# Causal attention in two softmax passes: from group by group in nine steps to one stream of items, the second pass 22 items behind the first

**Profiler page.** The page is one execution under the profiler, slowest core; times in us unless marked ns, Lnnn a source line. Parts: engine busy times, 40 slices in busy tenths (PEclk is TensorE's granted clock), DMA queues, the critical chain, the costliest instruction groups (busy, mean ns, idle before and its releaser), DMA issues.

```text
span 5906.1 us, 163733 instructions
## 1 busy us (share of the span) xinstructions
PE 5179.1 (88%) x71504; PEld 3133.2 (53%) x71696; DVE 3948.9 (67%) x5079; ACT 2684.4 (45%) x3457; POOL 2643.7 (45%) x947
## 2 busy tenths in 40 slices
PE   8899889988998899989998899867777887798999
PEld 5566556664666466646665566532222222246776
DVE  5988488956986588748983889437566666623333
ACT  1565445644665365535653556421444444451111
POOL 2888378845885488628881788310000000000000
PEclk7999899989999899989998999875888888888999
DMA  1111101110111011101111111020111000100000
GB/s 51 31 37 37 46 27 37 39 53 19 39 37 60 12 38 37 39 34 35 37 39 40 31 37 39 20 62 14 17 18 17 12 12 12 17 33 2 4 4 5
DMA packets 94224, 173.85 MB, mean 29 GB/s; under 512 B 23641, under 2 KB 35554, under 8 KB 91874
## 3 DMA queue, kind: packets, MB, share of 16 engines
q1 hardware_dynamic: 93538, 163.67, 10.6%
HBM read 55.71 MB, written 8.39 MB: 11 GB/s over the span
## 4 chain that ended last, share of the span: by engine, by line
PE 76%; DVE 8%; issue 5%; ACT 4%; DMA 3%; POOL 2%; SPq 1%; DVEq 0%; ACTq 0%; POOLq 0%
PE D L1127 7%; PE D L1046 6%; PE D L1061 5%; PE D L1068 5%; PE D L1191 4%; PE D L978 4%; PE D L1219 4%; PE D L1310 4%; PE D L1085 4%; PE D L1026 3%; PE D L1206 3%; PE D L1094 3%; PE D L1096 3%; PE D L1034 3%; DVE mxp L818 3%
## 5 line engine op out<-in xcount | busy, mean ns | idle before, releaser
L423 POOL TENSOR_TENSOR rn<-ss,mhalf 128x32 f32<-128x32 f32 x192 | 1212.2, 6313 | 314.3 <-DVE ss L711 312.2
L818 DVE TENSOR_REDUCE mxp<-D 128x1 f32<-128x512 f32 (+3 forms) x1280 | 722.2, 606 | 417.6 <-PE D L1194 268.9
L612 ACT ACTIVATE hh<-D 128x1024 f32<-128x1024 f32 (+1 forms) x320 | 283.8, 936 | 605.5 <-PE D L1209 477.0
L1127 PE MATMUL D<-PTb,V 64*64 64x32 f32 x24576 | 415.7, 222 | 60.2 <-issue 42.8
L769 DVE TENSOR_TENSOR TOK<-D,RA 128x1024 f32<-128x1024 f32 x384 | 466.4, 1215 | 0.0
L428 POOL TENSOR_TENSOR hh<-hh,rr 128x1024 f32<-128x1024 f32 x192 | 364.6, 1899 | 219.8 <-DVE rr L739 219.5
L432 POOL TENSOR_TENSOR XC<-XC,TOK 128x1024 f32<-128x1024 f32 x132 | 311.5, 2360 | 335.2 <-DVE TOK L769 335.0
L1127 PEld LDWEIGHTS D<-PTb,V 64*64 64x64 f32 x24576 | 396.7, 138 | 102.5 <-issue 102.1
L709 DVE TENSOR_REDUCE ss<-TOK 128x32 f32<-128x2048 f32 x192 | 436.9, 2276 | 1.1 <-POOL rn L423 1.1
L558 ACT ACTIVATE V<-D 128x512 f32<-128x512 f32 x384 | 229.3, 597 | 451.5 <-PE D L1094 384.7
L263 POOL TENSOR_TENSOR rstd<-var_s,mhalf 128x4 f32<-128x4 f32 x96 | 96.3, 1007 | 717.2 <-DVE var_s L238 717.2
(11 more groups left out here) (219 smaller groups left out, 10307.2 us busy)
## 6 DMA issues: line engine op xcount, KB each, us to landing
V<-V SPq DMA_DIRECT2D x936, 64.0 KB, 2.0
V<-V SPq DMA_DIRECT2D x192, 192.0 KB, 2.4
RA<-tabs_dram SPq DMA_DIRECT2D x6, 2048.0 KB, 7.8
RB<-watt_dram SPq DMA_DIRECT2D x6, 2048.0 KB, 12.2
parts_dram<-hh SPq DMA_DIRECT2D x48, 128.0 KB, 2.3
RA<-parts_dram SPq DMA_DIRECT2D x12, 384.0 KB
TOK<-parts_dram SPq DMA_DIRECT2D x36, 128.0 KB
RB<-parts_dram SPq DMA_DIRECT2D x12, 384.0 KB
```

Of the source, the lines that this page charges most:

```text
L423: pool.tensor_tensor(rn[:, st % 2, :], ss[:, :], mhalf[:, :], ALU.pow).then_inc(s["powed"], 1)
L612: act.activation(PTE[n % 2][:, 2 * half:2 * half + 2, 0:CH - r * P], ST2[half][:, :, 0:CH - r * P], ACT.Exp, scale=float(HD) ** -0.5)\
L818: dve.tensor_reduce(mxp[:, h, qt, kc:kc + 1], PB[2 + n % 2][:, 0:first_pass_keys(qt, kc)], AX.X, ALU.max).then_inc(s["max1"], 1)
L1127: m = pe.matmul(D01[64 * h:64 * h + 64, at:at + WIN], VW[n % 2][ks, (0 if r % 2 else 2) + h, p * DH:(p + 1) * DH], PTb[ks, p * P + 32 * r: ...
```

**Old kernel.**

| what | us |
|---|---|
| median of 3 runs | 5901.07 (5898.83 to 5901.5) |
| profiled execution | 5908.11 |
| its span | 5906.1 |
| TensorE busy | 5179.1 (88%) |
| VectorE busy | 3948.9 (67%) |
| ScalarE busy | 2684.4 (45%) |
| POOL busy | 2643.7 (45%) |
| granted TensorE clock, mean | 0.916 |

**Task.**

```python
q = (x @ Wq.T).reshape(B, S, H, hd).transpose(0, 2, 1, 3)      # k, v alike; B, S = 2, 2048; H, hd = 16, 8
...
scores = jnp.einsum('bhcd,bhsd->bhcs', qi, k) * scale
mask = kpos[None, :] <= qpos[:, None]
scores = jnp.where(mask, scores, jnp.finfo(scores.dtype).min)
p = jax.nn.softmax(scores, axis=-1)
return (None, jnp.einsum('bhcs,bhsd->bhcd', p, v))
...
return out @ Wo.T
```

**Modification.** The nine steps become one stream of 320 + 22 iterations, unrolled. Iteration `at` does item `at` of pass one and item `at - 22` (`LAG`) of pass two, counted through all groups. A pass-one item is now (query tile, key chunk) for all four heads: two *units* of two heads, F with hp = 1 and 0. A pass-two item has two units too, S with hp = 0 and 1. Each unit fills one pair of banks; the pairs `D01`, `D23`, `D67` rotate over all units (`pair_of`), and a unit waits for the reader of the unit three before it (`released_by`). TensorE's order in an iteration is S0, F1, the values of the item before (called V in the prediction), S1, F0. VectorE reduces two heads in one instruction. `PTE` has three buffers. The maxima are finished chunk by chunk (four in a group), split on POOL, and written by 12 small DMAs a chunk. ScalarE copies the output (`copy_o`) and issues the nine key DMAs of a stack, SP the three query DMAs; both go out when the second pass of the group before last has ended. In pass two the mask on the diagonal is no longer added by a matmul: POOL sets the entries to zero after the exp (`mask_diagonal`), and the values of that item wait for it.

```diff
-        FIRST = [(h, qt, kc) for h in range(GH) for qt in range(NT) for kc in range(qt // 4 + 1)]
...
+        FIRST = [(qt, kc) for qt in range(NT) for kc in range(qt // 4 + 1)]
+        assert len(FIRST) == ITEMS
+        TOTAL = NG * ITEMS
+        LAG = 22
+        ENDS = [4, 12, 24, 40]
...
+        def units_at(at):
+            return [(kind, at, hp) for kind, hp in (("S", 0), ("F", 1), ("S", 1), ("F", 0))
+                    if (at >= LAG if kind == "S" else at < TOTAL)]
...
+        def pair_of(unit):
+            return PAIR[UNIT_NO[unit] % 3]
...
+        def released_by(unit):
+
+            m = UNIT_NO[unit] - 3
+            if m < 0:
+                return None, 0
+            kind, at, hp = UNITS[m]
+            return ("exp2", 2 * (at - LAG) + hp + 1) if kind == "S" else ("max1", 2 * at + 2 - hp)
...
-            def load_stacks(p, hg):
+            def load_queries(g):
...
+                if g >= 2:
...
+                                 scr[0, p, hg * GH:(hg + 1) * GH].rearrange("h s d n -> (s d) h n"))\
                       .then_inc(s[f"stacks_in{p}"], 16)
-                    for r in range(PARTS):
-                        sp.dma_start(KST[p][(rep * 3 + r) * 8:(rep * 3 + r + 1) * 8, :].rearrange("r (h n) -> r h n", h=GH),
-                                     scr[1, p, bass.ds(hg * GH, GH), rep].rearrange("h d n -> d h n"))\
-                          .then_inc(s[f"stacks_in{p}"], 16)
-
-            def max_rows(p, g):
...
+            def max_rows(cg):
...
-                                 nT[64 * (part % 2):64 * (part % 2) + 64, part // 2, :]).then_inc(s[f"neg_rows{p}"], 16)
-
-            load_stacks(0, 0)
-            load_stacks(1, 0)
...
+            load_queries(0)
+            load_queries(1)
+            for cg in range(CHUNKS):
+                max_rows(cg)
+                if cg % CB == 1 and cg // CB + 1 < NG and cg // CB >= 1:
...
+            def mask_diagonal(i):
+
+                pool.wait_ge(s["exp2"], 2 * i + 2)
+                pool.affine_select(out=PTE[i % 3][:, :, 0:P], in_=PTE[i % 3][:, :, 0:P], compare_op=ALU.is_ge, fill=0.0, base=0,
+                                   pattern=[[0, GH], [1, P]], channel_multiplier=-1).then_inc(s["masked"], 1)
...
+            def split_max(cg):
...
+                pool.wait_ge(s["max_all"], cg + 1)
...
+            for at in range(TOTAL + LAG):
+                if chunk_end(at - 1) is not None:
+                    split_max(chunk_end(at - 1))
+                if at >= LAG:
+                    i = at - LAG
+                    g, n = divmod(i, ITEMS)
+                    if n == 2 and g + 1 < NG:
+                        gather_v(g + 1)
+                    if ITEM[n][1] >= 4 * ITEM[n][0]:
+                        mask_diagonal(i)
             norm_pool(pool, K_MOE)
...
@@ -600,25 +650,51 @@
...
+            def load_keys(g):
...
+                if g >= 2:
+                    act.wait_ge(s["pv2"], (g - 1) * ITEMS)
...
+                        act.dma_start(KST[p][(rep * 3 + r) * 8:(rep * 3 + r + 1) * 8, :].rearrange("r (h n) -> r h n", h=GH),
+                                      scr[1, p, hg * GH:(hg + 1) * GH, rep].rearrange("h d n -> d h n"))\
+                           .then_inc(s[f"stacks_in{p}"], 16)
...
+            def exps(i):
...
+            def copy_o(cg):
...
+            for at in range(TOTAL + LAG + 4):
+                if chunk_end(at - LAG - 2) is not None:
+                    copy_o(chunk_end(at - LAG - 2))
+                if 0 <= at - LAG < TOTAL:
+                    exps(at - LAG)
+                g, n = divmod(at - LAG, ITEMS)
+                if n == 2 and g >= 1 and g + 1 < NG:
...
-            def first_pass(g, p, n):
...
+            def first_pass(at, hp):
...
+                    pe.wait_ge(s[f"stacks_in{g % 2}"], 192 * (g // 2 + 1))
+                sem_name, count = released_by(("F", at, hp))
+                if count:
+                    pe.wait_ge(s[sem_name], count)
+                banks = pair_of(("F", at, hp))
...
-                    m = pe.matmul(bank[:, keys - P:keys], ident_b[:, :], tri_q[:, :], start=False, stop=True)
+                    for x in range(2):
+                        m = pe.matmul(banks[:, x * CH + keys - P:x * CH + keys], ident_b[:, :], tri_q[:, :], start=False, stop=True)
                 m.then_inc(s["score1"], 1)
...
-            def second_scores(g, p, n):
...
-                        q0 = h * SEQ + c * CH + r * P
-                        m = pe.matmul(ST2[half][:, x, 0:CH - r * P], KST[p][0:KR + 3, h * SEQ + kt * P:h * SEQ + (kt + 1) * P],
-                                      QST[p][0:KR + 3, q0:q0 + CH - r * P], start=True, stop=kt < 4 * c)
-                        if kt >= 4 * c:
-                            m = pe.matmul(ST2[half][:, x, 0:P], ident_b[:, :], tri_k[:, :], start=False, stop=True)
-                    m.then_inc(s["score2"], 1)
-
...
+            def second_values(i):
...
-                pe.wait_ge(s["exp2"], 2 * (g * ITEMS + n + 1) + 2)
-                if kt == 0:
...
-            def att_step(g, p1, loads1, loads2, g1=True, g2=True):
...
+            for at in range(TOTAL + LAG + 4):
+                i = at - LAG
+                if 0 <= i < TOTAL:
+                    second_scores(i, 0)
+                if at < TOTAL:
+                    first_pass(at, 1)
+                if 1 <= i <= TOTAL:
+                    second_values(i - 1)
+                if 0 <= i < TOTAL:
+                    second_scores(i, 1)
+                if at < TOTAL:
+                    first_pass(at, 0)
+                if chunk_end(at - 3) is not None:
+                    turn_max(chunk_end(at - 3))
+                if chunk_end(i - 3) is not None:
+                    turn_o(chunk_end(i - 3))
+            pe.wait_ge(s["o_stored"], CHUNKS)
```

More of the change, by code:

```diff
@@ L1212, in second_values @@
-            def second_values(g, p, n):
+                if hp == 0 and kt == 0:
+                    cg = g * CB + c
+                    pe.wait_ge(s[f"neg_rows{cg % 2}"], 16 * PARTS * GH * (cg // 2 + 1))
+                sem_name, count = released_by(("S", i + LAG, hp))
+                pe.wait_ge(s[sem_name], count)
+                banks = pair_of(("S", i + LAG, hp))
+                for x in range(2):
+                    h = 2 * hp + x
+                    m = pe.matmul(banks[:, x * CH:x * CH + CH - r * P], KST[g % 2][0:KR + 3, h * SEQ + kt * P:h * SEQ + (kt + 1) * P],
+                                  QST[g % 2][0:KR + 3, h * SEQ + c * CH + r * P:h * SEQ + (c + 1) * CH], start=True, stop=True)
@@ L1227, in turn_o @@
+            def turn_o(cg):
+                misc_free()
+                pe.wait_ge(s["o_copied"], cg + 1)
                 for b in range(NBLK):
```

338 lines of the change are left out of this document (151 added, 187 removed).

**Estimate beforehand.** Load, single-pass steps and waits, 419 of the attention stage's 1310 us, engaged only one or two engines; terms 33 + 43 + 947 + 4 + 64 = 1091 us, 219 less, gave 5682 us, range 5630 to 5765.

**Outcome.** Faster: a run takes 3.5% less time than it did.

| | before | after |
|---|---|---|
| median, us | 5901.28 (5898.83 to 5908.23, 4 runs) | 5695.66 (5687.74 to 5711.5, 4 runs) |
| profiled execution, us | 5908.11 | 5697.51 |
| its span, us | 5906.1 | 5695.7 |
| granted TensorE clock, mean | 0.916 | 0.933 |

The ratio is 0.9653, with a 95% interval of 0.9631 to 0.9676: 206 us or 3.5% faster. The forecast was 5682, so it was 13.7 us too low, inside the range. The prediction's terms are read from the windows of the stage, as the earlier trace rows of before (stretch, length, busy PE, PEld, DVE, ACT, POOL, clock, DMA share, GB/s): the load, the first 22 items, the 298 combined iterations, the last 22 items.

The account below looks back on a forecast made before the run.

Parts of the forecast that it names:

- last 22 items: Pass two alone at the stream's end: S1, exp, V as one chain, 2.69 us per full item, 64 us taken.
- The chain of a full iteration: Combined iterations: F1 waits for the exp of S1 three units back, then V and next S1; 3.21 us.
- The six waits: TensorE's waits for stack loads: covered by about 50 us of earlier issue, priced at nothing; 186 us without cover.
- The mask: POOL's mask on diagonal items, ahead of V: 0.88 us for 4 x 128, on the path.
- The group of 40: Stream time per 40 items, full and diagonal iterations plus DMA issues, POOL work and copies: 127.1 us.
- signs by which I said it would be wrong: Stream outside 3.1 to 3.3 us per item, ScalarE still over 3 us at DMAs, or row waits each fourth chunk.
- rival a: Mask and small waits at upper ends: mask 1.2 (+33), rows (+24), ScalarE's issues (+13); 5752 us, chance 0.17.
- Rival (b): Clock dips in diagonal quartets, 1.5 us each in 30 quartets: +45, 5727 us; chance 0.12.
- Rival (c): Clock stays at 1.2 GHz in the stream, 2.3 us more per iteration, up to 6367 us; chance 0.05.
- Rival (e): Mask costs 0.53 us and V's 0.09 gap vanishes: -33 and -12, 5637 us; chance 0.14.
- Rival (d): Stack loads not covered, so the six waits come back: 5868 us; chance 0.04.
- VectorE not the bound, POOL's split no gain: In the stream VectorE needs 2.44 of 3.21 us, so moving the maxima split to POOL gains nothing.

Follow-up runs that it names:

- e6: The e5 kernel with V ahead of F1 in TensorE's order; median 5788.97 us, ratio 0.9800.
- e7: The e5 kernel with V of 512 or 384 columns cut into two column parts, after F1 and after F0; median 5611.83 us, ratio 0.9512.
- e1: The changed kernel with the nine key DMAs moved from ScalarE to SP, behind its query DMAs; median 5674.62 us, ratio 0.9607.
- e10: The changed kernel with stack loads from the third group on issued at item 12 of the group before, not item 2; median 5728.72 us, ratio 0.9711.
- e5: The changed kernel with key DMAs on SP, V gathered at item 14, and maxima turned one iteration earlier; median 5651.34 us, ratio 0.9583.
- e4: The changed kernel with the split maxima turned and copied one iteration earlier; median 5676.37 us, ratio 0.9618.
- e12: The e5 kernel with VectorE reducing each head in its own instruction; median 5655.07 us, ratio 0.9576.
- e9: The e5 kernel with V in two column parts, but whole at chunk starts, before item 12 and in the last 22 items; median 5605.26 us, ratio 0.9501.

**Why the prediction was right, point by point.**

| term, us | forecast | measured |
|---|---|---|
| first load | 33 | 36.3 |
| first 22 items | 43 | 41.4 |
| 298 combined iterations, with the clock's rise | 951 | 967.1 |
| last 22 items | 64 | 67.2 |
| stage | 1091 | 1112.0 |
| rest of the program (4598.0 before) | 4598 | 4585.5 |

- **The chain of a full iteration.** Right: 3.23 to 3.24 against 3.21, with the steps of the timeline as foretold, and e6 moved it by the amount that the chain gives. e7 shows that it was the chain and not TensorE's work.
- **The six waits.** They are gone, and the loads are covered, as foretold. The 32 us that I called the time of a load are the time of a wait; the load itself takes 25.3 to 28.6 us before, and as long with one issuing queue as with two (e1, e10). Nothing hung on it at 50 us of cover. (The 419 us of load, single-pass steps and waits add up to 417, or 421 with the last wait; no term rests on it.) The one run with less cover is e10, at the edge.
- **The mask.** 0.635 us, not 0.88: the operation at 128 columns of bf16 was a poor base. It lies nearer to the memset's slope. The Trainium skill, GPSIMD Engine Reference, section 3.1, has 769 ns for 512 elements as its best case; the trace has less than that, and the measurement decides. It was on the path as forecast: four diagonal items at the higher clock take 11.5 to 11.8 us (3.50, 3.17, 2.64, 2.11 to 2.45 in e5) against 11.8.
- **The group of 40.** This is the step that was mis-sized, in two terms that partly cancel. Without its stands a group takes 122.0 (e5) where the sum has 127.1 - 1.5 - 1.2 = 124.4: that is 2.4 too much, from the mask and from narrow neighbours of diagonal items, which take 2.64 where I had 3.21. The stands were put at 2.7 and cost 7.6. Two of the signs by which I said it would be wrong did come: ScalarE stood still for more than 3 us at its DMAs (3.58 us without an exp), and TensorE waited for rows at the last chunk of seven groups (1.2 to 1.5 us). Over 298/40 groups, -18 and +36 give +18, against the 16 by which the stream was over. That the total came within 14 us is in part luck: without the 18 the stream would have been 34 over, and the stage, 21 us over its 1091, began 13 us earlier than before, which the change doesn't explain.
- **The clock.** I priced the waits by their length. ScalarE's stand was put at 2.0 us and was worth 4.1, since what followed it ran at 1.2 GHz. The waits for rows sum to 8.9 us in seven (forecast nothing, 24 in rival a) and were worth 26 (e4).
- **Rival (b)** had the mechanism and its size (+45; e5 finds 55 for the stands and the falls together), but at the wrong place: e5 has all 30 diagonal quartets, and its clock stays up in them. **Rival (c)** did not come in the stream; e7 shows its form at the two ends. **Rival (e)**, the mask at 0.53, was nearer on the mask than my value (0.635). **Rival (d)** did not come: no wait for a stack but the first.
- **VectorE not the bound, POOL's split no gain.** Right for VectorE (e12). POOL's split by itself was not tested.
- **The last 22 items.** 67.2 in place of 64: 2.70 us per full item (2.69 forecast), but the clock is 0.85 on average, lower behind the diagonal items.

Left open: what makes the clock fall. One wait of 1.09 us for the mask never brought it down (e1, six groups), waits of 1.2 us and more for rows did in most groups but not in all, and two waits of together some 2.2 us did in some groups of e4 and not in others. Open too is what raises it at the start of the stream: it first rose 3 us after the first V in e5, 18 in e12 and 24 in e1.

**What to carry to other kernels.**

Price a wait of TensorE not by its length alone but by what stands behind it: where the granted clock falls afterwards, as it did in most groups here, a wait of some 1.3 us cost 3 to 4. So keep DMA issues off the engine that TensorE is waiting for, and give small transfers on the path an iteration more. And don't take the length of a wait for the length of the transfer at its end: look for when it was issued.

Then look for the place where TensorE waits for a buffer because too little work lies between two uses of it. Here four short units ran between two long V, and the fourth had to wait; cutting V in two and putting a part among the units gave 32 to 34 us in the stream with more work (e9, e7), but only where TensorE stays at 2.4 GHz.
